# First attention with fp32 probabilities and values, and score products over 64 rows without a stacked tile

## The chip, the cores and the metric

The kernel runs on all 8 cores of one Trainium2 chip. Each core works on its own batch element of x (512 tokens of 128 channels); the cores do not exchange anything. The metric is the device time in microseconds of the slowest core. One execution was profiled, and the profile page and the trace are those of its slowest core (core 3).

## What is computed

A transformer block: an attention with 16 heads of 64 channels and rotary positions plus a Fourier term, a feed-forward with binarised weights, a chunked attention with 16 heads of 8, and the same feed-forward again. Each is applied to a layer norm and added to x. The change touches the first attention, cut here to its core:

```python
qkv = layernorm(x) @ w_qkv.T                  # 16 heads of 64
q, k, v = (to_heads(t) for t in split(qkv, 3))
q = q * cos + rotate_half(q) * sin + fenc     # the same for k
dots = einsum('bhid,bhjd->bhij', q, k) * 64 ** -0.5
attn = softmax(dots)                          # over j, 512 tokens
out = einsum('bhij,bhjd->bhid', attn, v)
x = x + out @ w_out.T + b_out
```

## The kernel before

The five engines run programs written by hand (`pe_program`, `act_program`, `sp_program`, `pool_program`, `dve_program` for TensorE, ScalarE, SyncE's DMA queue, GpSimd and VectorE); each engine executes its instructions in the order written, and semaphores (`wait_ge`, `then_inc`) order the engines among each other.

**Steps and units.** The first attention goes over 8 pairs of heads, one `Step` each (g, 0 to 7), and in each step over 4 units u of 128 queries. A unit has both heads of the pair and all 512 keys: 2 x 4 blocks of 128 x 128 scores, transposed (keys on the partitions, queries on the columns). Work is pipelined: step g projects q and k for step g + 2 (`query`, `key`) and v for g + 1 (`project_v`), runs `by_heads` for its own units, `values` two units later, and `turn_out` and `project_out` for the step before. `finish()` does what is left after step 7.

**fp32 accuracy from fp16 parts.** A factor is held as a high fp16 part and the fp16 rest, and a product is three fp16 matmuls: high x high, high x low, low x high (`three_products`, L73 to L75). For the rotated q and k these are `rot_hi` (ScalarE, L871) and `rot_lo` (GpSimd, L562), with head 0 on partitions 0 to 63 and head 1 on 64 to 127.

**by_heads(g, u)** on TensorE: `shift(…, True)` writes minus the maximum of the scores into the bank (L642, 2 matmuls), `high_products` adds high x high over 64 rows, the two heads in turn (L655, 8 matmuls), `cross_products` adds both mixed products in one matmul over 128 rows (L667, 8 matmuls) from the tile `cross`, in which the high part of one factor lies above the low part of the other. Then `score` computes the untransposed scores for unit u + 2 for their maximum (L681, 2 matmuls), and `shift(…, False)` ends the sum.

**The tile cross** is filled by DMA from SyncE's queue (`stack_half`, L969, 8 DMAs a step), in the same queue as `move_partners` (L959, 8 DMAs a step), which brings the partner rows of the rotation. Unit 0 of a step waits on `stack_in`.

**The probabilities.** ScalarE takes the exponential of the 128 x 1024 scores in place in PSUM (L847) and copies it to fp16 (`pt_hi`, L855); VectorE subtracts the copy from the exponential (`pt_lo`, L1064). v likewise: `v_full` (L878), `v_hi` (L886), `v_lo` (GpSimd, L989).

**values(g, u)** on TensorE multiplies them: for each head and each of 4 key blocks 3 fp16 matmuls (L710 to L712), the probabilities stationary (128 x 128) and v moving (64 columns, and one of ones for the sum of the softmax), 24 a unit.

**Other work of the steps.** VectorE: the maximum (L1056), the cosine product (L1039), `normalise` (L1071, L1073). GpSimd: the rest of the rotation (L541, L553, L556). ScalarE: `copy_full` (L863), which feeds `move_partners`. The transposes of the output are L725 and L744, its projection is L735 (`project_out`) and L754 (`last_output`), both fp32 matmuls. `fill` (L81) are matmuls with no use but activity. `act_later` and `dve_later` prepare constants for the later parts in pieces, one in a step.

Of the kernel before, what the change touches and what calls it, by code (L numbers as in the profile page):

```python
# [14 lines left out]
P = 128  # L15
# [143 lines left out]
class Prepare:  # L159


    def __init__(self, nc, ctx, raw, d, x_all, ident, minus_half, wa, wf, wb, turn_bank, four_bank):
# [51 lines left out]
        self.dve_pieces = {1: 0, 2: 1, 4: 2, 5: 3, 6: 4}  # L214
# [99 lines left out]
    def dve_later(self, dve, piece):  # L314
# [6 lines left out]
        elif piece == 1:  # L321
            dve.wait_ge(self.alpha_reduced, 1)
            dve.tensor_scalar(wf["alpha1"][:], wf["alpha1"][:], 1.0 / DIM, None, ALU.mult)
            dve.tensor_scalar(wb["qk_bias"][:], self.bias_raw[:], BSCALE, None, ALU.mult).then_inc(self.bias_scaled, 1)
            dve.wait_ge(self.bias_scaled, 1)
            for which in range(2):
                dve.tensor_scalar(wb["low_bias"][:, which, :], wb["qk_bias"][:, which, :],
                                  wb["low_rows"][:, which:which + 1], None, ALU.mult)
# [88 lines left out]
def first_attention(nc, ctx, raw, d, x_all, ident, minus_half, banks, wa, wf, wb, f1, between):  # L417
# [11 lines left out]
    HQ = 2  # L429
# [46 lines left out]
    pt_hi_ready = s.sem("pt_hi_ready")  # L476
    pt_split = s.sem("pt_split")
# [80 lines left out]
    def rotated_lo(eng, g, which):  # L558

        eng.wait_ge(rot_hi_ready[which], g.number + 1)  # L560
        at_least(eng, rot_split[which], g.number)
        eng.tensor_tensor(rot_lo[:, g.par(), which, :], cos_part[:, g.par(), which, :],  # L562
                          rot_hi[:, g.par(), which, :], ALU.subtract).then_inc(rot_split[which], 1)

    def pe_program(pe):
# [25 lines left out]
        def query(g):  # L591
# [4 lines left out]
            elif g.first(4):  # L596
                at_least(pe, v_copied, n - 1)
# [27 lines left out]
        def shift(g, u, own):  # L625
# [3 lines left out]
            if own:  # L629
# [4 lines left out]
                if not (g.first() and u < 2):  # L634
                    pe.wait_ge(pt_split, n - 1)
# [12 lines left out]
        def high_products(g, u):  # L648

            par = g.par()  # L650
            q = slice(u * P, (u + 1) * P)
            for j in range(TILES):
                for h in range(HQ):
                    rows = slice(h * A_HEAD, (h + 1) * A_HEAD)
                    pe.matmul(turned[:, u % 2, h, j, :], rot_hi[rows, par, 1, j * P:(j + 1) * P],  # L655
                              rot_hi[rows, par, 0, q], start=False, stop=False, skip_group_check=True)

        def cross_products(g, u):
# [6 lines left out]
            for h in range(HQ):  # L665
# [1351 lines left out]
```

## Time and profile before

| | us |
|---|---|
| median of 3 runs | 197.4 (195.29 to 199.35) |
| the profiled execution, time | 196.34 |
| the profiled execution, span of its slowest core | 194.5 |
| spans of the 8 cores | 189.4 to 194.5 |
| the first attention's steps, from the first shift to the last | 23.7 to 129.4 |

The span runs from the first to the last instruction of the core. A duration of a matmul or a load of weights in the trace includes the time through the pipeline, and several are in flight at once; the distance from one start to the next says how long one keeps the engine. PE is TensorE's matmuls, PEld its loads of the stationary operand, DVE is VectorE, ACT ScalarE, POOL GpSimd, SP and SPq SyncE and its DMA queue. Each row names the line of the kernel, the tile written, then the tiles read.

### The profile page before, as it was taken

How to read it: one execution, taken by the hardware profiler on the slowest of the kernel's cores; microseconds unless marked ns; L12 is line 12 of the kernel's file. 1: busy time of each engine (PE TensorE's matmuls, PEld its weight loads, DVE VectorE, ACT ScalarE, POOL GpSimd, SP SyncE). 2: the span in 40 equal slices, each digit the busy share in tenths (PEclk: the TensorE clock that was granted, in tenths of full speed). 3: DMA queues.
4: the chain of work that ended last, by engine and by line, in shares of the span. 5: the costliest groups of instructions: out<-in, count | busy, mean ns of one | idle time of the engine just before them, and what ended most of it. 6: DMA issues, size and time to landing. Idle time of an engine off the chain costs nothing.

```text
span 194.5 us, 6071 instructions; the slowest of 8 cores (189.4 to 194.5 us)
## 1 busy us (share of the span) xinstructions
PE 169.6 (87%) x2419; PEld 120.8 (62%) x2419; DVE 153.0 (79%) x283; ACT 137.0 (70%) x218; POOL 99.6 (51%) x110
## 2 busy tenths in 40 slices
PE   1998839999689999699998999989997899998675
PEld 1932315758458677377777777869685576565464
DVE  3579938999959999979999898966547988877432
ACT  3134319989959999789999896875559386553583
POOL 0218994797699598597996937000321040202320
PEclk9999999999969999889999999999999999999999
DMA  4798443323332323324143130000000000000001
GB/s 111 216 297 296 111 111 96 86 56 80 89 83 58 80 73 82 81 75 104 49 105 97 30 79 7 3 3 0 3 0 0 3 0 3 2 3 0 0 3 56
DMA packets 11723, 12.81 MB, mean 66 GB/s; under 512 B 3056, under 2 KB 8848, under 8 KB 11568
## 3 DMA queue, kind: packets, MB, share of 16 engines
q1 hardware_dynamic: 11552, 12.17, 23.1%
q8 instruction: 19, 0.31, 0.7%
q10 hardware_dynamic: 144, 0.26, 0.4%
q14 instruction: 8, 0.07, 0.1%
HBM read 4.82 MB, written 0.26 MB: 26 GB/s over the span
## 4 chain that ended last, share of the span: by engine, by line
PE 53%; SPq 17%; DVE 8%; issue 8%; ACT 8%; DMA 4%; POOL 1%; DVEq 0%; ACTq 0%
PE m_banks L667 7%; SPq L969 4%; PE m_banks L642 4%; PE m_banks L710 3%; PE m_banks L1199 3%; SPq L959 3%; PE m_banks L681 3%; DMA ah_cross<-ah_rot_lo 3%; SPq L236 3%; ACT m_banks L847 3%; PE m_banks L73 3%; PE m_banks L712 3%; PE m_banks L81 3%; PE m_banks L711 3%; PE m_banks L735 2%
## 5 line engine op out<-in xcount | busy, mean ns | idle before, releaser
L1056 DVE TENSOR_REDUCE ah_neg_max<-m_banks 128x2 bf16<-128x1024 f32 x32 | 38.8, 1214 | 5.0 <-PE m_banks L681 4.9
L1064 DVE TENSOR_TENSOR ah_pt_lo<-m_banks,ah_pt_hi 128x1024 f16<-128x1024 f32 x32 | 39.0, 1219 | 4.4 <-ACT ah_pt_hi L855 4.2
L847 ACT ACTIVATE m_banks<-m_banks 128x1024 f32<-128x1024 f32 x32 | 32.6, 1020 | 9.1 <-PE m_banks L642 8.9
L855 ACT ACTIVATE ah_pt_hi<-m_banks 128x1024 f16<-128x1024 f32 x32 | 32.8, 1025 | 0.9
L710 PE MATMUL m_banks<-ah_v_hi,ah_pt_hi 128*128 128x65 f16 x256 | 27.8, 198 | 0.1
L711 PE MATMUL m_banks<-ah_v_lo,ah_pt_hi 128*128 128x64 f16 x256 | 27.6, 195 | 0.0
L710 PEld LDWEIGHTS m_banks<-ah_v_hi,ah_pt_hi 128*128 128x128 f16 x256 | 23.7, 99 | 6.2 <-issue 5.5
L712 PE MATMUL m_banks<-ah_v_hi,ah_pt_lo 128*128 128x65 f16 x256 | 27.5, 196 | 0.0
L667 PE MATMUL m_banks<-ah_cross 128*128 128x128 f16 x256 | 20.6, 225 | 6.8 <-DMA ah_cross<-ah_rot_lo 3.6
L711 PEld LDWEIGHTS m_banks<-ah_v_lo,ah_pt_hi 128*128 128x128 f16 x256 | 24.1, 100 | 0.1
L712 PEld LDWEIGHTS m_banks<-ah_v_hi,ah_pt_lo 128*128 128x128 f16 x256 | 24.1, 99 | 0.0
L553 POOL TENSOR_TENSOR ah_sin_part<-ah_sin_part,aw_four 128x512 f32<-128x512 f32 x15 | 19.2, 1277 | 7.8 <-DVE ah_sin_part L1047 6.9
L667 PEld LDWEIGHTS m_banks<-ah_cross 128*128 128x128 f16 x256 | 15.1, 100 | 10.6 <-issue 4.3
L541 POOL TENSOR_TENSOR ah_sin_part<-ah_sin_part,aw_sin 128x512 f32<-128x512 f32 x12 | 15.2, 1268 | 11.7 <-DMA ah_sin_part<-ah_qk_full 11.6
L562 POOL TENSOR_TENSOR ah_rot_lo<-ah_cos_part,ah_rot_hi 128x512 f16<-128x512 f32 x16 | 18.7, 1181 | 4.0 <-ACT ah_rot_hi L871 3.9
L556 POOL TENSOR_TENSOR ah_cos_part<-ah_cos_part,ah_sin_part 128x512 f32<-128x512 f32 x15 | 19.7, 1316 | 1.2
L642 PE MATMUL m_banks<-t_unit,ah_neg_max 64*128 64x256 bf16 x128 | 18.1, 279 | 1.2 <-DVE ah_pt_lo L1064 1.0
L1608 ACT ACTIVATE b_probs_t<-m_banks 128x512 f32<-128x512 f32 x16 | 9.5, 596 | 9.1 <-PE m_banks L1455 9.1
L871 ACT ACTIVATE ah_rot_hi<-ah_cos_part 128x512 f16<-128x512 f32 x16 | 10.0, 628 | 6.0 <-POOL ah_cos_part L556 5.3
L681 PE MATMUL m_banks<-ah_rot_hi 64*128 64x512 f16 x64 | 12.9, 400 | 1.3 <-ACT ah_rot_hi L871 0.7
L1039 DVE TENSOR_TENSOR ah_cos_part<-m_banks,aw_cos 128x512 f32<-128x512 f32 x16 | 10.9, 684 | 2.9 <-PE m_banks L75 2.5
L642 PEld LDWEIGHTS m_banks<-t_unit,ah_neg_max 64*128 64x128 bf16 x128 | 6.3, 93 | 9.9 <-issue 6.9
(218 smaller groups left out, 416.5 us busy)
## 6 DMA issues: line engine op xcount, KB each, us to landing
ah_sin_part<-ah_qk_full SPq DMA_DIRECT2D x48, 64.0 KB, 2.1
ah_cross<-ah_rot_hi SPq DMA_DIRECT2D x32, 64.0 KB, 2.0
ah_cross<-ah_rot_lo SPq DMA_DIRECT2D x32, 64.0 KB, 2.0
p_w_raw<-in_w_a SPq DMA_DIRECT2D x1, 1152.0 KB, 10.9
aw_cos<-in_cos SPq DMA_DIRECT2D x2, 256.0 KB, 5.1
aw_sin<-in_sin SPq DMA_DIRECT2D x2, 256.0 KB, 6.4
aw_wo<-in_wo_a SPq DMA_DIRECT2D x1, 512.0 KB, 9.3
p_w_raw<-in_w_a SPq DMA_DIRECT2D x2, 192.0 KB, 5.9
```

The costliest lines, as they stand in the source:

```text
L553: eng.tensor_tensor(sin_of, sin_of, four[:, which, :], ALU.add).then_inc(sin_steps[which], 1)
L556: eng.tensor_tensor(cos_of, cos_of, sin_of, ALU.add).then_inc(rotated[which], 1)
L642: done = pe.matmul(turned[:, u % 2, h, :, rows], neg_max[rows, u, h:h + 1].to_broadcast([half, P]), unit[rows, rows].unsqueeze(1).to_broad ...
L667: done = pe.matmul(turned[:, u % 2, h, j, :], cross[:, par, 1, h, j * P:(j + 1) * P], cross[:, par, 0, h, q], start=False, stop=False, ski ...
L681: done = pe.matmul(scores[:, h, :], rot_hi[rows, par, 0, q], rot_hi[rows, par, 1, :], start=True, stop=True)
L710: pe.matmul(to[:, 0:HEADCOLS], p_hi, v_hi[:, par, j, h, :], start=(j == 0), stop=False)
L711: pe.matmul(to[:, 0:A_HEAD], p_hi, v_lo[:, par, j, h, :], start=False, stop=False)
L712: done = pe.matmul(to[:, 0:HEADCOLS], p_lo, v_hi[:, par, j, h, :], start=False, stop=(j == TILES - 1))
L847: act.activation(turned[:, u % 2, :, :, :], turned[:, u % 2, :, :, :], ACT.Exp).then_inc(exp_ready, 1)
L855: act.activation(pt_hi[:, u, :, :, :], turned[:, u % 2, :, :, :], ACT.Copy).then_inc(pt_hi_ready, 1)
L1056: dve.tensor_reduce(neg_max[:, u, :], scores[:], AX.X, ALU.max, negate=True).then_inc(max_ready, 1)
L1064: dve.tensor_tensor(pt_lo[:, u, :, :, :], turned[:, u % 2, :, :, :], pt_hi[:, u, :, :, :], ALU.subtract).then_inc(pt_split, 1)
```

## The change

- The exponential is written straight to SBUF as fp32 (`probs`); the fp16 copy `pt_hi` and VectorE's `pt_lo` are gone, with their waits (`pt_split` becomes `exp_ready`).
- v is copied once, as fp32 (`v_own`, `value_own`); `v_full`, `v_hi`, `v_lo` are gone.
- `values` has 8 fp32 matmuls a unit in place of 24 fp16 ones.
- `all_products` replaces `high_products` and `cross_products`: the three kinds of products one after the other, all over 64 rows with the heads in turn, 24 matmuls in place of 16. It waits on `rot_split`. The tile `cross` and `stack_half` with its DMAs are gone. `rotated_lo` now waits for the products of two steps back. Four fill matmuls in the first unit are gone.
- The scale of `alpha1` and of the second attention's biases goes from VectorE's piece 1 to ScalarE's pieces 0 and 1.

```diff
@@ act_later
         if piece == 0:
             act.wait_ge(self.later_in, self.LATER)
+            act.activation(wb["qk_bias"][:], self.bias_raw[:], ACT.Copy, scale=BSCALE).then_inc(self.bias_scaled, 1)
...
         elif piece == 1:
             act.activation(wf["w2"][:], self.w2t_raw[:], ACT.Sign).then_inc(self.signs_ready, 1)
+            act.wait_ge(self.alpha_reduced, 1)
+            act.activation(wf["alpha1"][:], wf["alpha1"][:], ACT.Copy, scale=1.0 / DIM)
+            act.wait_ge(self.bias_scaled, 1)
+            for which in range(2):
+                act.activation(wb["low_bias"][:, which, :], wb["qk_bias"][:, which, :], ACT.Identity,
+                               scale=wb["low_rows"][:, which:which + 1])
@@ rotated_lo
         at_least(eng, rot_split[which], g.number)
+        if not g.first(2):
+            eng.wait_ge(products_ready, 4 * g.number - 4)
@@ shift
                 if not (g.first() and u < 2):
-                    pe.wait_ge(pt_split, n - 1)
+                    pe.wait_ge(exp_ready, n - 1)
@@ in place of high_products and cross_products
+        def all_products(g, u):
...
             if u == 0:
-                pe.wait_ge(stack_in[0], MOVES * (g.number + 1))
-                pe.wait_ge(stack_in[1], MOVES * (g.number + 1))
-            for h in range(HQ):
+                pe.wait_ge(rot_split[0], g.number + 1)
+                pe.wait_ge(rot_split[1], g.number + 1)
+            for of_k, of_q in ((rot_hi, rot_hi), (rot_hi, rot_lo), (rot_lo, rot_hi)):
                 for j in range(TILES):
-                    done = pe.matmul(turned[:, u % 2, h, j, :], cross[:, par, 1, h, j * P:(j + 1) * P],
-                                     cross[:, par, 0, h, q], start=False, stop=False, skip_group_check=True)
+                    for h in range(HQ):
+                        rows = slice(h * A_HEAD, (h + 1) * A_HEAD)
+                        done = pe.matmul(turned[:, u % 2, h, j, :], of_k[rows, par, 1, j * P:(j + 1) * P],
+                                         of_q[rows, par, 0, q], start=False, stop=False, skip_group_check=True)
             done.then_inc(products_ready, 1)
@@ by_heads
             shift(g, u, True)
-            high_products(g, u)
-            if g.first() and u == 0:
-                fill(banks[:, 6, :], 4)
-            cross_products(g, u)
+            all_products(g, u)
@@ values
             if u == 0:
-                pe.wait_ge(v_split, g.number + 1)
-            pe.wait_ge(pt_split, 4 * g.number + u + 1)
+                pe.wait_ge(v_ready, g.number + 1)
+            pe.wait_ge(exp_ready, 4 * g.number + u + 1)
...
-                    p_hi, p_lo = pt_hi[:, u, h, j, :], pt_lo[:, u, h, j, :]
-                    pe.matmul(to[:, 0:HEADCOLS], p_hi, v_hi[:, par, j, h, :], start=(j == 0), stop=False)
-                    pe.matmul(to[:, 0:A_HEAD], p_hi, v_lo[:, par, j, h, :], start=False, stop=False)
-                    done = pe.matmul(to[:, 0:HEADCOLS], p_lo, v_hi[:, par, j, h, :], start=False,
+                    done = pe.matmul(to[:, 0:HEADCOLS], probs[:, u, h, j, :], v_own[:, par, j, h, :], start=(j == 0),
                                      stop=(j == TILES - 1))
@@ exps on ScalarE, in place of exps and probs_hi
-            act.activation(turned[:, u % 2, :, :, :], turned[:, u % 2, :, :, :], ACT.Exp).then_inc(exp_ready, 1)
...
             if not g.first():
                 act.wait_ge(pv_ready, n - 3)
-            act.activation(pt_hi[:, u, :, :, :], turned[:, u % 2, :, :, :], ACT.Copy).then_inc(pt_hi_ready, 1)
+            act.activation(probs[:, u, :, :, :], turned[:, u % 2, :, :, :], ACT.Exp).then_inc(exp_ready, 1)
@@ sp_program, stack_half removed
-        for n in range(1, STEPS + 1):
-            moving = n in range(EARLY, STEPS)
-            stack_half(n - 1, 0, 0)
-            if moving:
-                move_partners(n, 0)
-            stack_half(n - 1, 0, 1)
-            stack_half(n - 1, 1, 0)
-            if moving:
-                move_partners(n, 1)
-            stack_half(n - 1, 1, 1)
+        for n in range(EARLY, STEPS):
+            for which in range(2):
+                move_partners(n, which)
```

## Rows read from the trace of the kernel before

**Rows 1.** The page, parts 1 (busy time by engine) and 4 (chain that ended last).
```profile
PE 169.6 (87%) x2419; PEld 120.8 (62%) x2419; DVE 153.0 (79%) x283; ACT 137.0 (70%) x218; POOL 99.6 (51%) x110
...
PE 53%; SPq 17%; DVE 8%; issue 8%; ACT 8%; DMA 4%; POOL 1%; DVEq 0%; ACTq 0%
```

**Rows 2.** Windows: stretch, length, busy PE, PEld, DVE, ACT, POOL, then clock, DMA.
```profile
29.85:129.37 99.52, 93.00 (x1562) 68.30 (x1560) 90.60 (x115) 89.27 (x122) 72.48 (x68) 0.97 0.27 68
94.05:107.22 13.17, 12.60 (x220) 9.27 (x218) 12.71 (x16) 12.68 (x19) 11.22 (x10) 1.00 0.32 82
78.08:94.05 15.97, 14.03 (x216) 10.22 (x215) 14.28 (x18) 13.90 (x20) 12.22 (x11) 0.89 0.34 86
```

**Rows 3.** Waits of PE: who waited for whom, us in total, times, longest.
```profile
PE m_banks L667 <- DMA ah_cross<-ah_rot_lo: 3.6, 3, 2.1
```

**Rows 4.** Timeline of PE in step 4: start, duration, line, tiles, count.
```profile
87.37 0.22 PE L73 MATMUL m_banks<-aw_w_hi,pn_xt_hi 128*128 128x128 f16 x1
...
88.14 0.28 PE L642 MATMUL m_banks<-t_unit,ah_neg_max 64*128 64x256 bf16 x2
88.26 0.39 PE L655 MATMUL m_banks<-ah_rot_hi 64*128 64x128 f16 x8
88.58 0.62 PE L667 MATMUL m_banks<-ah_cross 128*128 128x128 f16 x8
89.13 0.39 PE L681 MATMUL m_banks<-ah_rot_hi 64*128 64x512 f16 x2
89.36 0.27 PE L642 MATMUL m_banks<-t_unit,ah_neg_max 64*128 64x256 bf16 x2
...
89.56 0.20 PE L710 MATMUL m_banks<-ah_v_hi,ah_pt_hi 128*128 128x65 f16 x1
...
90.29 0.63 PE L725 MATMUL m_banks<-m_ident,ah_heads_out 128*128 128x128 f32 x4
90.86 0.28 PE L642 MATMUL m_banks<-t_unit,ah_neg_max 64*128 64x256 bf16 x2
```

**Rows 5.** The same timeline, the end of step 4 and the start of step 5.
```profile
92.33 1.16 PE L735 MATMUL m_banks<-aw_wo,ah_ot 128*128 128x128 f32 x8
...
93.33 0.19 PE L710 MATMUL m_banks<-ah_v_hi,ah_pt_hi 128*128 128x65 f16 x1
...
94.05 0.38 PE L73 MATMUL m_banks<-pn_xt_hi,aw_w_hi 128*128 128x512 f16 x1
...
94.80 0.28 PE L642 MATMUL m_banks<-t_unit,ah_neg_max 64*128 64x256 bf16 x2
```

**Rows 6.** Groups by line of DVE and ACT: count, busy us, mean ns.
```profile
L1064 DVE TENSOR_TENSOR ah_pt_lo<-m_banks,ah_pt_hi 128x1024 f16<-128x1024 f32 x32 | 39.0, 1219 | 4.4 <-ACT ah_pt_hi L855 4.2
L855 ACT ACTIVATE ah_pt_hi<-m_banks 128x1024 f16<-128x1024 f32 x32 | 32.8, 1025 | 0.9
```

**Rows 7.** Timeline of the start: GpSimd, ScalarE and TensorE in step 0.
```profile
17.22 2.66 POOL L562 TENSOR_TENSOR ah_rot_lo<-ah_cos_part,ah_rot_hi 128x512 f16<-128x512 f32 x2 [0.74 <-ACT ah_rot_hi L871]
...
26.18 0.60 ACT L863 ACTIVATE ah_qk_full<-m_banks 128x512 f32<-128x512 f32 x1 [3.06 <-DVE ah_cos_part L1039]
...
28.22 0.61 PE L667 MATMUL m_banks<-ah_cross 128*128 128x128 f16 x8 [3.03 <-DMA ah_cross<-ah_rot_hi]
```

**Rows 8.** Groups by line of PEld, loads of the stationary operand: mean ns.
```profile
L710 PEld LDWEIGHTS m_banks<-ah_v_hi,ah_pt_hi 128*128 128x128 f16 x256 | 23.7, 99 | 6.2 <-issue 5.5 <-DVE ah_pt_lo L1064 0.5
L735 PEld LDWEIGHTS m_banks<-aw_wo,ah_ot 128*128 128x128 f32 x32 | 3.9, 191 | 1.7 <-ACT ah_ot L892 1.7
L1469 PEld LDWEIGHTS m_banks<-b_probs_t,t_v_cols 128*32 128x32 f32 x128 | 2.5, 108 | 1.9 <-issue 0.3
```

**Rows 9.** Timeline between 131.0 and 131.3 us: TensorE from idle.
```profile
131.11 0.30 PEld L754 LDWEIGHTS m_banks<-aw_wo,ah_ot 128*128 128x128 f32 x2 [0.48 <-issue]
131.14 0.35 PE L754 MATMUL m_banks<-aw_wo,ah_ot 128*128 128x128 f32 x1 [0.39 <-ACT ah_ot L892]
```

**Rows 10.** Timeline of PE after step 7: the first output projection.
```profile
131.14 1.58 PE L754 MATMUL m_banks<-aw_wo,ah_ot 128*128 128x128 f32 x12 [0.39 <-ACT ah_ot L892]
```

More of the change, by code:

```diff
@@ L320, in dve_later @@
                               apply_absolute_value=True).then_inc(self.alpha_reduced, 1)
[L321 to L328, printed above, removed]
         elif piece < 4:
@@ L435, in first_attention @@
     rot_lo = s.sb("rot_lo", [P, 2, 2, SEQ], F16)
-    cross = s.sb("cross", [P, 2, 2, HQ, SEQ], F16)
     qk_full = s.sb("qk_full", [P, 2, SEQ], F32)
-    v_full = s.sb("v_full", [P, SEQ], F32)
-    v_hi = s.sb("v_hi", [P, 2, TILES, 2, HEADCOLS], F16)
-    v_lo = s.sb("v_lo", [P, 2, TILES, 2, A_HEAD], F16)
+    v_own = s.sb("v_own", [P, 2, TILES, 2, HEADCOLS], F32)
     unit = between.unit
     neg_max = s.sb("neg_max", [P, UNITS, HQ], BF16)
-    pt_hi = s.sb("pt_hi", [P, UNITS, HQ, TILES, P], F16)
-    pt_lo = s.sb("pt_lo", [P, UNITS, HQ, TILES, P], F16)
+    probs = s.sb("probs", [P, UNITS, HQ, TILES, P], F32)
     inv_sum = s.sb("inv_sum", [P, 2 * HQ], F32)
@@ L646, in shift @@
                 done.then_inc(turned_ready, 1)
[L648 to L652, printed above, removed]
-                for h in range(HQ):
[L654 to L658, printed above, removed]
+        def all_products(g, u):
             par = g.par()
@@ L918, in step @@
             exps(g, 2)
-            probs_hi(g, 2)
             if last.there() and nxt.there():
                 copy_out(last)
-            if nxt.there():
-                value_hi(nxt)
             exps(g, 3)
@@ L960, in move_partners @@
                              qk_full[other, which, :]).then_inc(partners_in[which], 16)
-        def stack_half(n, which, half):
-            at_least(sp, products_ready, 4 * (n - 1))
-            of, ready = ((rot_hi, rot_hi_ready), (rot_lo, rot_split))[half]
-            sp.wait_ge(ready[which], n + 1)
-            to = half if which == 0 else 1 - half
-            for h in range(HQ):
-                sp.dma_start(cross[to * A_HEAD:(to + 1) * A_HEAD, n % 2, which, h, :],
-                             of[h * A_HEAD:(h + 1) * A_HEAD, n % 2, which, :]).then_inc(stack_in[which], 16)
         prep.sp_loads(sp)
         between.sp_loads(sp)
-        for n in range(1, STEPS + 1):
-            moving = n in range(EARLY, STEPS)
-            stack_half(n - 1, 0, 0)
-            if moving:
-                move_partners(n, 0)
-            stack_half(n - 1, 0, 1)
-            stack_half(n - 1, 1, 0)
-            if moving:
-                move_partners(n, 1)
-            stack_half(n - 1, 1, 1)
-    def pool_program(pool):
-        def value_lo(g):
-            pool.wait_ge(v_hi_ready, g.number + 1)
-            pool.tensor_tensor(v_lo[:, g.par(), :, :, :].rearrange("p t h c -> p (t h) c"),
-                               v_full[:].rearrange("p (a c) -> p a c", c=A_HEAD),
-                               v_hi[:, g.par(), :, :, 0:A_HEAD].rearrange("p t h c -> p (t h) c"),
-                               ALU.subtract).then_inc(v_split, 1)
+        for n in range(EARLY, STEPS):
+            for which in range(2):
+                move_partners(n, which)
+    def pool_program(pool):
         def add_out(g):
@@ L1010, in step @@
                     rotate(pool, which, later)
-            if nxt.there():
-                value_lo(nxt)
         prep.norm.pool_rstd(pool, 0)
@@ L1056, in maxima @@
             dve.tensor_reduce(neg_max[:, u, :], scores[:], AX.X, ALU.max, negate=True).then_inc(max_ready, 1)
-        def probs_lo(g, u):
-            n = 4 * g.number + u
-            dve.wait_ge(pt_hi_ready, n + 1)
-            if not g.first():
-                dve.wait_ge(pv_ready, n - 3)
-            dve.tensor_tensor(pt_lo[:, u, :, :, :], turned[:, u % 2, :, :, :], pt_hi[:, u, :, :, :],
-                              ALU.subtract).then_inc(pt_split, 1)
         def normalise(g, half):
@@ L1082, in step @@
                     times_cos(later, u, slot)
-                if u == 0 and last.there():
-                    probs_lo(last, 3)
-                if u == 1:
-                    probs_lo(g, 0)
                 maxima(g, u + 2)
```

46 lines of the change are left out of this document (13 added, 33 removed).

## The prediction

> **What bounds the kernel now.** I read the page's busy shares and its chain of waits first [rows 1]: TensorE is busy for 87% of the span and holds 53% of the chain that ended last; the SyncE queue holds 17%. A share over the whole span doesn't say which engine a step waits for, so next comes the table by windows [rows 2]. The stretch from 29.85 us (the key projection in step 0) to 129.37 us (the last transposes of step 7) is 99.52 us long. In the quiet step 5 (13.17 us) VectorE has 12.71 us of work, ScalarE 12.68 and TensorE 12.60: three engines are full at once. The step from 78.08 us took 15.97 us at a granted clock of 0.89; the waits [rows 3] put 3.6 us in all on DMA into the stacked tile.
>
> Busy TensorE time overlaps and hides drains, so I cost TensorE by the distance between starts. One unit in step 4 [rows 4]: shift at 88.14, high products at 88.26, cross products at 88.58, scores at 89.13, second shift at 89.36, values at 89.56, the next work at 90.29. So `by_heads` takes 1.42 us and `values` 0.73 us (24 fp16 matmuls, 30 ns each). A value projection is 0.77 (87.37 to 88.14), the transposes 0.57 (90.29 to 90.86), `project_out` 1.00 (92.33 to 93.33, eight records), a query or key projection about 0.75 (94.05 to 94.80) [rows 4, 5]; I take 0.74, which other steps show.
>
> TensorE's own work between 29.85 and 129.37: 11 projections of q and k 8.1, 7 of v 5.4, 6 groups of transposes 3.4, 4 `project_out` 4.0, the small fp32 work of step 7 1.3 (ten records at 0.111 and a switch, an estimate), four fill matmuls 0.9, 31 `by_heads` 43.6 (31 x 1.42, less 0.4 for the last two, which have no scores), 29 `values` 21.2. Sum 87.9. The other 11.6 us of the 99.5 are waits and matmuls at half clock after waits. That is all that freeing the other engines and dropping the DMAs can give in this stretch.
>
> **The change, part by part.**
>
> *ScalarE, VectorE, GpSimd.* The fp16 copy of the probabilities goes (32 x 1025 ns), so does the subtraction on VectorE (32 x 1219 ns) [rows 6]; also the fp16 copy of v and its low half. Each of ScalarE and VectorE loses over 4 us of a 13.17 us step [rows 2, 6]. What moves from VectorE to ScalarE (a scale of alpha and three tiny bias operations) falls into this new free time. Neither engine can then hold TensorE; the cover for all of it is TensorE's longer step. The exponential still takes one ScalarE pass of about 1 us, and its reader, `values`, comes two units later.
>
> *Cross products.* Before: 0.12 shift, 0.32 for eight high products (64 rows, alternating halves of the array), 0.55 for eight cross products over 128 rows [rows 4]. The eight high records last 0.39 us with ends, each some 0.22, so they start 25 ns apart on average, 55 ns a pair; the rest of the 0.32, 0.10, is the switch to 128 rows, and the 0.55 (8 x 56 ns) holds another 0.10 for the switch back. After: 24 products over 64 rows, 12 pairs x 55 = 0.67 us, no switch. So 0.87 becomes 0.67: 0.20 us gained a unit. Bounds: 0 if a switch stays for another reason, 0.20 if none does; I take 0.20.
>
> *Stacking DMAs.* The 64 stack copies leave SyncE's queue. `cross_products` no longer waits for them; `all_products` waits for `rot_split`, which GpSimd makes one step ahead. In step 0 that is ready at 19.88 (17.22 + 2.66), while the first cross product ran at 28.22 after 3.03 us of waiting for a DMA [rows 7]. What is late next there is the key projection: it needs `full_copied`, which ScalarE finishes at 26.78 (26.18 + 0.60) [rows 7]. So it starts at about 26.8 where it started at 29.85: 3.05 us gained, not more. The new wait of `rotated_lo` (products of two steps back) is met when it is reached; behind it on GpSimd are the rotations, and for them the wait is no longer than for `rot_hi`, which had the same condition.
>
> *Values in fp32.* Eight matmuls a unit, 128 x 128 probabilities stationary, 65 columns moving. Here is the price that decides. `project_out` and `last_output` are fp32 with a 128 x 128 stationary operand: each matmul leaves two load and two matmul records (four matmuls, eight records), and eight records take 1.00 us to the next work, 0.111 each and 0.11 for a first load that nothing hides [rows 5]. Their moving operand has 128 columns, ours 65, so the question is whether 0.111 is set by the load or by the columns. Two rows speak for the load. First, an fp32 load of 128 columns lasts 191 ns and one of 32 columns 108 [rows 8]: 0.86 ns a column, so 110 ns for 128 columns apart from what is fixed; the fp16 load of 128 columns lasts 99. Second, where the queue of loads starts from idle, the first matmul record appears at 131.14, and two loads from 131.11 together last 0.30 us with 0.19 for one [rows 8, 9]: the second starts 0.11 us after the first, not when the matmul has entered. So a load holds its path for 0.105 to 0.111 us (the lower by the rounding of 0.30 and 0.19), and with two loads a matmul the 16 records need 16 x 0.111 = 1.78 us however few columns move. For the first load I add 0.07 (between 0 and the 0.11 of `project_out`): 1.85 us, 1.12 more than the 0.73 of now. Bounds: 1.68 (16 x 0.105) and 1.89 by the load; 0.96 if columns set the pace (60 ns a record, twice the 30 of fp16); 2.66 if load and matmul don't overlap (16 x (110 + 56), the matmul at 65 of 128 columns). `project_out` excludes the last as far as equal lengths can: its loads and matmuls do overlap.
>
> The page "TensorE: Matmul & The Clock Gate" of the Trainium skill, section "Weight-path perf modes", says that the fast weight load isn't used for fp32. That speaks against this change; the trace agrees, with 191 ns against 99 for a load [rows 8]. By its section "Back-to-back issue gap" alone (columns / 2.4 GHz + 2.5 ns) a pass of 65 columns would take 30 ns, two passes 59 ns; that would be the first rival's pace.
>
> **The sum**, against the profiled execution (span 194.5, time 196.34, below the median of 197.4 but within 195.29 to 199.35). Work in the stretch: 87.9 - 31 x 0.20 + 29 x 1.12 = 87.9 - 6.2 + 32.5 = 114.2 us. Waits that stay: 1.5 (0 to 4; a `project_out` that waits for the transposed output, the starts of steps). From 26.8 it ends at 142.5, where it ended at 129.37: +13.1. After it, three more `values` (3 x 1.12 = 3.4), less the 0.39 us wait for the copied transposes [rows 10] and some 0.3 of other waits that longer `values` now cover: +2.7. The rest of the program isn't touched. In all +15.8: span 210.3, time 212.1. I predict 212 us.
>
> **The rivals.**
>
> *The moving columns set the pace, not the load (faster).* `values` then takes 0.96 + 0.07 = 1.03 us, +0.30 a unit. Work 87.9 - 6.2 + 8.7 = 90.4; with shorter steps the waits are larger, say 4 us, so it ends at 26.8 + 94.4 = 121.2, 8.2 us earlier; the tail gives 0.2 more. 188 us. It speaks for this that the 0.111 us comes from matmuls with 128 moving columns, where both explanations give the same; against it the spacing of two loads from idle [rows 9]. The point from which it decides: with 4 us of waits, 26.8 + 87.9 - 6.2 + 4 + 32x less 0.7 in the tail equals the old 129.4 at x = 0.55 us a unit, that is `values` of 1.28 us or 76 ns a record; below 68 ns it is faster by over 2%. Chance 0.08.
>
> *The load hides partly, and gains and losses cancel.* From 68 to 83 ns a record the time is within 2% (by the same sum, 32 x 0.12 us either way). No row shows such a value. With what lies above, up to 100 ns: chance 0.04, of which 0.03 within 2%.
>
> *Load and matmul in sequence.* 2.66 us a unit, 0.81 more than forecast, 32 x 0.81 = 26: 238 us. Against it the `project_out` rows. Chance 0.03.
>
> *A new wait instead of the old ones*: `all_products` waits for GpSimd's low halves at step starts, as it did for the DMA, 1 to 2 us in six steps, with perhaps half clock after it: 218 to 224 us. Against it: GpSimd has 11.22 us in a step of 13.17 [rows 2], loses the value operation, and the step grows to about 16. Chance 0.05.
>
> *Nothing but the forecast*: chance 0.80, with its own range 207 to 217 from 1.68 to 1.89 us a unit (-5.4 and +1.3), a cross gain of 0 (+6.2, unlikely in full) and waits of 0 to 4 (-1.5 and +2.5).
>
> The range 206 to 219 leaves out the faster rival and most of the partial one, and holds a little of the new wait. Two per cent is about what a measurement of this kernel can tell from no change. Faster 0.08, same 0.03, slower 0.89.
>
> **What would show each step.** Right: load records of `values` 0.11 us apart, about 191 ns long; a quiet step of about 16 us in place of 13.17; ScalarE and VectorE below 9 us of work in it, and TensorE gaps near nothing; the 24 products in 0.67 us with the scores right behind; the key projection of step 0 near 26.8. Wrong: `values` records 60 ns apart (then the time falls below 190); a gap before the first products of a step; products at 56 ns each and not each pair (+0.67 us a unit, 233 us); a granted clock below that of now in the quiet steps.

## The result and the profile after

The changed kernel takes **210.0 us** (median of 10 runs; the kernel before 197.3 in 10 runs beside it): the ratio is 1.067, 95% interval 1.062 to 1.072. Slower by 12.7 us, where 212 us (+15.8 on the profiled execution) was forecast. Two of the ten runs took 232 us, with two cores at a granted clock of 0.87; the ratio and its interval leave such slow runs out. The profiled execution took 209.93 us, with a span of 208.1 on core 2; the eight cores lie between 206.2 and 208.1.

The page of the kernel after, its busy shares and its chain of waits by engine, against [rows 1]:

```profile
PE 192.1 (92%) x2415; PEld 151.0 (73%) x2415; DVE 118.4 (57%) x247; ACT 103.6 (50%) x182; POOL 91.7 (44%) x102
PE 79%; DVE 9%; DMA 4%; issue 3%; ACT 2%; SPq 2%; POOL 1%; DVEq 0%; ACTq 0%
```

TensorE is now 79% of the chain of waits, where it was 53% beside the 17% of the SyncE queue. The windows of the same kernel, the stretch from the first key projection to the last transposes, then quiet step 5 (columns: stretch and its length; busy us of PE, PEld, DVE, ACT, POOL, each with its count; granted clock; DMA share; GB/s), against [rows 2]:

```profile
26.37:140.91 114.54, 114.41 (x1577) 95.99 (x1577) 59.07 (x80) 58.01 (x88) 67.66 (x63) 1.00 0.12 30
97.36:113.41 16.05, 16.05 (x216) 13.38 (x217) 8.19 (x11) 8.50 (x13) 10.39 (x10) 1.00 0.14 35
```

TensorE is busy for all but 0.13 us of a stretch of 114.54. The quiet step takes 16.05 us for 13.17, and VectorE and ScalarE have 8.19 and 8.50 us of work in it for 12.71 and 12.68. One unit of step 4 in the timeline of PE, against [rows 4]:

```profile
89.79 0.28 PE L634 MATMUL m_banks<-t_unit,ah_neg_max 64*128 64x256 bf16 x2
89.91 0.39 PE L651 MATMUL m_banks<-ah_rot_hi 64*128 64x128 f16 x8
90.13 0.39 PE L651 MATMUL m_banks<-ah_rot_lo,ah_rot_hi 64*128 64x128 f16 x8
90.36 0.39 PE L651 MATMUL m_banks<-ah_rot_hi,ah_rot_lo 64*128 64x128 f16 x8
90.58 0.38 PE L665 MATMUL m_banks<-ah_rot_hi 64*128 64x512 f16 x2
90.81 0.28 PE L634 MATMUL m_banks<-t_unit,ah_neg_max 64*128 64x256 bf16 x2
91.02 2.00 PE L690 MATMUL m_banks<-ah_v_own,ah_probs 128*128 128x65 f32 x16
92.86 0.61 PE L703 MATMUL m_banks<-m_ident,ah_heads_out 128*128 128x128 f32 x4
```

`values` runs from 91.02 to 92.86: 1.84 us where it took 0.73. The 24 products take 0.67 us (89.91 to 90.58), and the scores follow at once. After step 7 `values` stands behind fp32 work over all 128 rows. The timelines there, first PE, then PEld:

```profile
140.91 0.66 PE L703 MATMUL m_banks<-m_ident,ah_heads_out 128*128 128x128 f32 x4
141.41 1.90 PE L690 MATMUL m_banks<-ah_v_own,ah_probs 128*128 128x65 f32 x16
143.14 1.55 PE L732 MATMUL m_banks<-aw_wo,ah_ot 128*128 128x128 f32 x12
...
150.33 0.38 PE L144 MATMUL m_banks<-m_ident,f_normed 128*128 128x128 f32 x2
```

```profile
141.30 1.86 PEld L690 LDWEIGHTS m_banks<-ah_v_own,ah_probs 128*128 128x128 f32 x16
```

Eight matmuls of the code leave 16 loads and 16 matmul records. The loads last 1.86 us together and 192 ns one by one (below), so they start (1.86 - 0.19) / 15 = 0.111 us apart. Here the first load lies under the transposes and `values` takes 1.73 us (141.41 to 143.14), 0.108 a record; behind the shift it takes 1.84, 0.11 more for a first load that nothing hides. The costliest groups of the page, for the loads against [rows 8]:

```profile
L690 PE MATMUL m_banks<-ah_v_own,ah_probs 128*128 128x65 f32 x512 | 63.4, 277 | 0.0
L690 PEld LDWEIGHTS m_banks<-ah_v_own,ah_probs 128*128 128x128 f32 x512 | 59.6, 192 | 3.1
L988 DVE TENSOR_REDUCE ah_neg_max<-m_banks 128x2 bf16<-128x1024 f32 x32 | 39.2, 1224 | 28.2 <-PE m_banks L665 28.1
```

The start, in the timeline of POOL, DVE, ACT and PE of the kernel after, against [rows 7]:

```profile
17.73 2.66 POOL L554 TENSOR_TENSOR ah_rot_lo<-ah_cos_part,ah_rot_hi 128x512 f16<-128x512 f32 x2 [0.74 <-ACT ah_rot_hi L843]
...
24.43 0.54 DVE L271 SCALAR_TENSOR_TENSOR aw_w_lo<-p_w_raw,aw_w_hi 128x384 f16<-128x384 f32 x1
...
25.67 0.60 ACT L835 ACTIVATE ah_qk_full<-m_banks 128x512 f32<-128x512 f32 x1 [2.05 <-DVE ah_cos_part L971]
...
26.37 0.38 PE L73 MATMUL m_banks<-pn_xt_hi,aw_w_hi 128*128 128x512 f16 x1
```

The operation of L271, ahead of the cosine product that the copy waits for, is this one in the timeline of DVE of the kernel before:

```profile
23.93 1.56 DVE L271 SCALAR_TENSOR_TENSOR aw_w_lo<-p_w_raw,aw_w_hi 128x384 f16<-128x384 f32 x1
```

The key projection starts at 26.37, 3.5 us earlier than at 29.85, right behind the copy that ends at 26.27. From there the whole difference of the spans adds up: -3.5 at the start; 114.54 for 99.52 in the stretch, +15.0; from the last transposes of step 7 to the first transposes of the feed-forward 9.42 us (140.91 to 150.33) for 7.51, +1.9; the rest 57.8 for 57.6, +0.2. Together +13.6, and 208.1 less 194.5 is 13.6. This compares the slowest core of one execution with the slowest of the other, and at the start that matters. The wait of 3.03 us in [rows 7] was core 3's alone: the seven other cores of the kernel before waited there for at most 1.2 us and have this projection at 26.1 to 27.4, the eight cores of the kernel after at 24.4 to 26.4. By the medians of the cores the start gained 1.7 us.

### The profile page after: what moved, and what is told of

Its sections match the earlier page's. It is cut to its first block, busy times and chain, and to the rows that moved or that the text cites. A ratio compares the mean times of both kernels' runs of the same rounds, so it can differ in the third digit from the quotient of the medians.

```text
span 208.1 us, 5860 instructions; the slowest of 8 cores (206.2 to 208.1 us)
## 1 busy us (share of the span) xinstructions
PE 192.1 (92%) x2415; PEld 151.0 (73%) x2415; DVE 118.4 (57%) x247; ACT 103.6 (50%) x182; POOL 91.7 (44%) x102
## 4 chain that ended last, share of the span: by engine, by line
PE 79%; DVE 9%; DMA 4%; issue 3%; ACT 2%; SPq 2%; POOL 1%; DVEq 0%; ACTq 0%
PE m_banks L690 29%; PE m_banks L651 10%; PE m_banks L634 6%; DMA aw_sin<-in_sin 4%; PE m_banks L665 3%; PE m_banks L81 3%; PE m_banks L1115 3%; PE m_banks L73 3%; PE m_banks L75 3%; PE m_banks L74 3%; PE m_banks L713 2%; PE m_banks L732 2%; PE m_banks L1360 2%; PE m_banks L703 2%; PE m_banks L1385 2%
## 5 line engine op out<-in xcount | busy, mean ns | idle before, releaser
L690 PE MATMUL m_banks<-ah_v_own,ah_probs 128*128 128x65 f32 x512 | 63.4, 277 | 0.0
L690 PEld LDWEIGHTS m_banks<-ah_v_own,ah_probs 128*128 128x128 f32 x512 | 59.6, 192 | 3.1
L827 ACT ACTIVATE ah_probs<-m_banks 128x1024 f32<-128x1024 f32 x32 | 32.7, 1021 | 19.3 <-PE m_banks L634 19.1
L835 ACT ACTIVATE ah_qk_full<-m_banks 128x512 f32<-128x512 f32 x12 | 7.2, 597 | 20.8 <-PE m_banks L75 18.5
L651 PE MATMUL m_banks<-ah_rot_hi,ah_rot_lo 64*128 64x128 f16 x256 | 12.4, 216 | 0.0
L651 PE MATMUL m_banks<-ah_rot_hi 64*128 64x128 f16 x256 | 12.4, 216 | 0.0
L651 PE MATMUL m_banks<-ah_rot_lo,ah_rot_hi 64*128 64x128 f16 x256 | 12.4, 216 | 0.0
L1711 DVE TENSOR_REDUCE b_neg_max<-m_banks 128x4 bf16<-128x512 f32 x16 | 10.7, 684 | 1.8 <-PE m_banks L1360 1.8
L129 POOL TENSOR_TENSOR f_rstd<-f_var_eps,m_minus_half 128x2 f32<-128x2 f32 (+1 forms) x5 | 3.2, 649 | 18.3 <-DVE f_var_eps L123 18.3
L1106 ACT ACTIVATE f_hidden<-m_banks,m_b,m_alpha 128x256 f32<-128x256 f32 (+1 forms) x20 | 8.8, 520 | 3.6 <-PE m_banks L1096 3.6
```

The lines of the kernel that those rows point to most:

```text
L651: done = pe.matmul(turned[:, u % 2, h, j, :], of_k[rows, par, 1, j * P:(j + 1) * P], of_q[rows, par, 0, q], start=False, stop=False, skip_ ...
L690: done = pe.matmul(to[:, 0:HEADCOLS], probs[:, u, h, j, :], v_own[:, par, j, h, :], start=(j == 0), stop=(j == TILES - 1))
L827: act.activation(probs[:, u, :, :, :], turned[:, u % 2, :, :, :], ACT.Exp).then_inc(exp_ready, 1)
L1711: dve.tensor_reduce(neg_max[:, v % 2, :], scores[:, v % 2, :, :], AX.X, ALU.max, negate=True).then_inc(max_ready, 1)
```

## The experiments

**1. What sets the pace of an fp32 matmul.** Two kernels change one size of `values` each. The first makes 64 of the 128 probability columns stationary, the second moves 33 of the 65 columns of the values:

```
-  done = pe.matmul(to[:, 0:HEADCOLS], probs[:, u, h, j, :], v_own[:, par, j, h, :], ...
+  done = pe.matmul(to[0:P // 2, 0:HEADCOLS], probs[:, u, h, j, 0:P // 2], v_own[:, par, j, h, :], ...   (e3)
+  done = pe.matmul(to[:, 32:HEADCOLS], probs[:, u, h, j, :], v_own[:, par, j, h, 32:HEADCOLS], ...      (e4)
```

> The changed kernel with 64 of the 128 columns of each probability block as stationary operand of the value matmuls: half of the queries' outputs are left out, the number of matmuls and the 65 moving columns stay. If the fp32 load sets the pace of 0.111 us a record, it falls to about 0.06 (load 54 ns, moving pass 54 ns), the 16 records take about 1.0 us, TensorE loses 0.8 us a unit or 26 us in all, and with some new waits the time is 185 to 189 us. If the pace comes from a fixed cost of an fp32 matmul or from its moving columns, the records stay 0.111 us apart and the time at 210 us.

> The changed kernel with 33 moving columns in the value matmuls (channels 32 to 63 and the column of ones) in place of 65: half of the channels are left out. If the load sets the pace, the records stay 0.111 us apart and the time within 0.5 us of the changed kernel (210 us). If moving columns count at all, for instance because load and matmul are partly in sequence, the 16 records of a unit get shorter: by 16 x 27 ns = 0.43 us a unit, 14 us in all, 196 us.

Measured: 187.59 us with 64 stationary columns (0.954 of before, 0.945 to 0.962), and 209.83 us with 33 moving columns (1.067, 1.057 to 1.077). The timeline of PE with 64 stationary columns, `values` and what follows it:

```profile
61.40 1.15 PE L690 MATMUL m_banks<-ah_v_own,ah_probs 128*64 128x65 f32 x16
62.48 0.39 PE L73 MATMUL m_banks<-pn_xt_hi,aw_w_hi 128*128 128x512 f16 x1
```

Its loads, in the timeline of PEld:

```profile
61.40 1.01 PEld L690 LDWEIGHTS m_banks<-ah_v_own,ah_probs 128*64 128x64 f32 x16
```

The same with 33 moving columns:

```profile
67.34 1.97 PE L690 MATMUL m_banks<-ah_v_own,ah_probs 128*128 128x33 f32 x16
69.15 0.38 PE L73 MATMUL m_banks<-pn_xt_hi,aw_w_hi 128*128 128x512 f16 x1
```

Sixteen records take 1.08 us (61.40 to 62.48) in the one and 1.81 (67.34 to 69.15) in the other, where the changed kernel needs 1.84. Half the stationary columns take away 41% of the time, half the moving columns 2%. The load sets the pace, and the rival of the moving columns is out. The load of 64 columns lasts 137 ns in the page of the first, the load of 128 columns 192: 55 ns for 64 columns, 0.86 a column. The loads of 64 columns start (1.01 - 0.14) / 15 = 0.058 us apart, those of 128 columns 0.111. The Trainium skill, page "TensorE: Matmul & The Clock Gate", section "LDWEIGHTS (loading the stationary operand)", gives stationary columns / 1.2 in ns, 53 ns for 64 columns and 107 ns for 128; the pace of these fp32 loads, 0.058 and 0.111 us, agrees within 0.005 us.

**2. The two halves of the change alone.** e1 is the kernel before with the products part only (24 products over 64 rows, no stacked tile, no stacking DMAs); e2 is the changed kernel with the stacked tile and its DMAs put back, so it has the values part only.

```
 def by_heads(g, u):            # e1, on the kernel before; e2 undoes it on the kernel after
     shift(g, u, True)
-    high_products(g, u)
-    if g.first() and u == 0:
-        fill(banks[:, 6, :], 4)
-    cross_products(g, u)
+    all_products(g, u)
```

> The products part alone: 24 products over 64 rows, no stacked tile and no stack DMAs, and probabilities and values as before in three fp16 products. My theory: the products part is a gain by itself. The key projection of step 0 starts near 26.8 in place of 29.85 (-3.0), the long steps from 50.42 and 78.08 lose their waits and the half clock after them (some -5), and TensorE's 0.20 us a unit gives little more, since ScalarE and VectorE have about 12.7 us of work in a step: -8 us, a ratio of 0.96 (0.95 to 0.97). Rival A: the two full engines hold everything but the start: -3 us, 0.985. Rival B: TensorE alone sets the steps, so its 0.20 us a unit comes on top: -14 us, 0.93.

> The other part alone: fp32 probabilities and values, cross products over 128 rows with the stacked tile and its DMAs as before. Theory: TensorE's work between the key projection of step 0 and the last transposes is 87.9 + 29 x 1.11 = 120.1 us, with nearly no waits left, because a step of 16.7 us hides the stack DMAs; from 29.85 it ends near 150.5, the tail adds 2.7: +24 us, a ratio of 1.12 (1.11 to 1.13). Rival: the DMA waits of the kernel before stay (5 us more with the half clock after them): 1.145.

Measured: e2 217.73 us (1.108, 1.100 to 1.116), e1 194.02 (0.988, 0.980 to 0.997). Values alone cost 20.8 us over the 196.92 of the kernel before beside it, where 24 were expected; 1.108 lies just below the expected 1.11 to 1.13. The stretch from the key projection of step 0 to the last transposes came out as expected, 120.2 us for 120.1.

With TensorE as the pace, dropping the stacked tile gives 217.73 - 210.01 = 7.7 us by the medians. Core 0 of both kernels shows where: its stretch is 120.21 us in e2 (26.79 to 147.00) and 114.55 in the changed kernel (25.21 to 139.76), 5.7 us less where 6.2 was counted for the products, and its start is 1.6 us earlier. The slowest cores differ by more, 217.2 - 208.1 = 9.1 us, 3.4 of it at the start (29.81 and 26.37). But 2.6 of the 3.4 were lost before the query projection, which no stacked tile holds up (26.12 and 23.48): there the slowest core of e2 ran nine fill matmuls, and its granted clock was 0.56 from 22.20 to 26.12.

In the kernel before, the same edit gives only 2.9 us: the expectation of 0.96 missed, and the number is near that of rival A. The start gave less than expected. On the slowest core of e1 the key projection is at 26.01, as it should be, but by the medians of the eight cores it moved only from 26.9 to 26.4. More was lost inside the steps, in a chain of events where VectorE ends step 2 and TensorE begins step 3. The timeline of PE, of DVE and of POOL of e1:

```profile
64.71 0.28 PE L642 MATMUL m_banks<-t_unit,ah_neg_max 64*128 64x256 bf16 x2 [3.10 <-DVE ah_pt_lo L1036]
...
59.16 1.66 DVE L271 SCALAR_TENSOR_TENSOR aw_w_lo<-p_w_raw,aw_w_hi 128x384 f16<-128x384 f32 x1
60.74 1.23 DVE L323 TENSOR_SCALAR m_alpha<-m_alpha 128x4 f32<-128x4 f32 x1
61.88 0.16 DVE L324 TENSOR_SCALAR m_qk_bias<-p_bias_raw 128x8 f32<-128x8 f32 x1
62.08 1.36 DVE L327 TENSOR_SCALAR m_low_bias<-m_qk_bias,m_low_rows 128x4 f32<-128x4 f32 x2
63.35 1.21 DVE L1036 TENSOR_TENSOR ah_pt_lo<-m_banks,ah_pt_hi 128x1024 f16<-128x1024 f32 x1
...
59.13 1.27 POOL L554 TENSOR_TENSOR ah_cos_part<-ah_cos_part,ah_sin_part 128x512 f32<-128x512 f32 x1
60.35 1.59 POOL L539 TENSOR_TENSOR ah_sin_part<-ah_sin_part,aw_sin 128x512 f32<-128x512 f32 x1
62.02 1.26 POOL L551 TENSOR_TENSOR ah_sin_part<-ah_sin_part,aw_four 128x512 f32<-128x512 f32 x1
```

And the same operations in the timeline of DVE of the kernel before, where GpSimd was idle from 63.76 to 65.99:

```profile
63.90 0.55 DVE L271 SCALAR_TENSOR_TENSOR aw_w_lo<-p_w_raw,aw_w_hi 128x384 f16<-128x384 f32 x1
64.37 0.16 DVE L323 TENSOR_SCALAR m_alpha<-m_alpha 128x4 f32<-128x4 f32 x1
64.63 0.36 DVE L327 TENSOR_SCALAR m_low_bias<-m_qk_bias,m_low_rows 128x4 f32<-128x4 f32 x2
```

The operations on four columns a row took 0.16 us (L323) and 0.36 (the two of L327). They take 1.23 and 1.36 when a GpSimd operation is under way at their start, and L323 ends with it (60.74 + 1.23 = 61.97, 60.35 + 1.59 = 61.94). L271 grows from 0.55 to 1.66 beside the GpSimd operation before and ends 0.42 after it. In all 1.11 + 1.07 + 1.00 = 3.2 us of VectorE, and the next probabilities' low half is late by that: TensorE stands still for 3.10 us. On every core of e1 L323 takes 1.23 or 1.24 us, on every core of the kernel before 0.15 or 0.16, and TensorE's longest wait for `pt_lo` in e1 is 1.9 to 3.1 us. The Trainium skill, page "SBUF — State Buffer", section "Who interferes with whom", says that VectorE and GpSimd share one pair of ports; when VectorE's instruction needs it too, in a 2-port mode or with two inputs in SBUF beside a GpSimd read, whichever starts second waits for the whole instruction of the other. The rows agree for L323 and L271; which mode VectorE was in no row shows. The windows of e1, the stall and what follows it (columns as above):

```profile
61.20:64.70 3.50, 0.41 (x2) 0.02 (x1) 3.46 (x6) 2.50 (x4) 3.34 (x4) 1.00 0.00 0
64.70:67.20 2.50, 2.36 (x46) 1.76 (x47) 2.47 (x5) 0.28 (x1) 2.11 (x2) 0.77 0.00 0
```

After the 3.1 us without a matmul the granted clock was 0.77 in the next 2.5 us: some of it went at the lower of the two levels, 1.2 GHz.

**3. The small pieces moved off VectorE.** e7 is e1 with the scale of alpha and the bias operations on ScalarE, as in the change; e9 is the changed kernel with them back on VectorE.

```
-        self.dve_pieces = {1: 0, 2: 1, 4: 2, 5: 3, 6: 4}
+        self.dve_pieces = {1: 0, 4: 2, 5: 3, 6: 4}      # e7; e9 the other way
 (and the four operations of piece 1 from dve_later to act_later)
```

> The run with the products part alone, and with it the move of the scale of alpha and of the biases from VectorE to ScalarE; probabilities and values stay in three fp16 products. In the products-only run the longest gap of TensorE in a step (3.1 us at 61.6 us, matmuls at half clock after it) waits for the VectorE subtraction, which stands behind four tiny bias operations that took 4.2 us beside GpSimd's rotation. Theory: these pieces are what cost the products-only run its gain in step 2; without them the gap and the half clock after it go, some 4 us: 190 us, a ratio to before of 0.966 (0.955 to 0.977). Rival: VectorE and ScalarE are full anyway, the stall comes back one or two operations later, and the time stays at 193 to 194 us, 0.988.

> The changed kernel with the scale of alpha and the bias operations back on VectorE, as before the change. Theory: VectorE has 8 of 16 us of work in a step and nothing on TensorE waits for it soon, so the time stays within 0.5 us of the changed kernel (210 us). Rival: the tiny operations, up to 1.2 us each beside GpSimd, delay a maximum and open a gap at TensorE as in the products-only run: +2 to 4 us.

Measured: e7 191.17 us (0.977, 0.974 to 0.981), at the upper edge of what was expected, and e9 209.99 (1.071, 1.064 to 1.078). In e9 L323 lasts 1.23 us too, and nothing is lost, since VectorE has 8.19 us of work in a step of 16. In e7 all cores keep a granted clock of 1.000, the 3.1 us stall is gone, and the longest wait of PE for `pt_lo` is now 0.6 to 1.6 us, by core. So the stall was one reason why e1 gave little. What remains fits three engines that are nearly full, as far as busy time shows it; no run freed one of them with the splits kept. From 50 to 127 us of e7 TensorE is busy for 69.4 us of the 77.0, VectorE for 71.4, ScalarE for 69.8. e7 keeps every split of the kernel before and is 2.3% faster than it.

**4. The order of the products.** The 24 products alternate between the halves of the array. e6 groups them four by four within each kind, e8 twelve by twelve:

```
-  for of_k, of_q in (...):  for j in range(TILES):  for h in range(HQ):
+  for of_k, of_q in (...):  for h in range(HQ):  for j in range(TILES):     (e6)
+  for h in range(HQ):  for of_k, of_q in (...):  for j in range(TILES):     (e8)
```

> The changed kernel with the order of the two inner loops of the 24 products exchanged: four products of one head (one half of the rows), then four of the other. Same matmuls, same count. If products of the two row halves run beside each other only where they alternate, four in a row of the same half take 56 ns each: 24 x 56 = 1.34 us in place of 0.67, less what overlaps at the changes of half; up to +0.67 us a unit, 21 us in all: 220 to 231 us. If the short distance of 28 ns is a property of 64-row matmuls, whatever their order, the time stays at 210 us.

> The changed kernel with all 12 products of one head (one half of the rows) and then all 12 of the other. With four and four the 24 products still took 0.67 us. Theory: TensorE runs the two halves as two streams of 56 ns a matmul each, and loads and matmuls waiting behind start early if their half is free; with 12 in a row the second head's products can't all start early, so the group takes between 0.67 and 1.34 us, I expect near 1.2 and +15 us or so: 222 to 228 us. Rival: the distance of 28 ns is a property of 64-row matmuls: 0.67 us again and 210 us.

Measured: e6 210.75 us (1.078, 1.066 to 1.089), with 0.67 us for the 24 products (64.16 to 64.83) as before. The 220 us and more of its expectation missed; its other branch has the number, 210 us, but not the reason, as e8 shows. e8 223.69 (1.144, 1.137 to 1.151). The timeline of PE of e8 within one unit:

```profile
63.57 0.38 PE L651 MATMUL m_banks<-ah_rot_hi 64*128 64x128 f16 x4
63.80 0.38 PE L651 MATMUL m_banks<-ah_rot_lo,ah_rot_hi 64*128 64x128 f16 x4
64.02 0.22 PE L651 MATMUL m_banks<-ah_rot_hi,ah_rot_lo 64*128 64x128 f16 x1
64.03 0.23 PE L651 MATMUL m_banks<-ah_rot_hi 64*128 64x128 f16 x1
64.08 0.22 PE L651 MATMUL m_banks<-ah_rot_hi,ah_rot_lo 64*128 64x128 f16 x1
...
64.93 0.28 PE L634 MATMUL m_banks<-t_unit,ah_neg_max 64*128 64x256 bf16 x2
```

The first eight of head 0 run alone, 56 ns apart; head 1 starts at 64.03, when four of head 0 are left, and the two go side by side. Products and scores take 1.36 us (63.57 to 64.93), where the changed kernel needs 0.90 (89.91 to 90.81): 0.46 more, 14.7 us in 32 units, and 13.7 were measured. So each half of the array (64 of the 128 rows) goes at 56 ns a matmul, the halves run at once, and a matmul for the free half starts early when it stands four behind, not when it stands twelve behind. The 0.67 us of the forecast (12 pairs x 55 ns) holds for this reason, and in fours the order is free.

**5. What the bound would be with cheap values.** If the time is lost on the fp32 loads alone, fp16 without a split must give it back. e5 and e5b (the same kernel again) keep one fp16 copy of probabilities and values and leave the low halves out:

```
-    v_own = s.sb("v_own", [P, 2, TILES, 2, HEADCOLS], F32)
-    probs = s.sb("probs", [P, UNITS, HQ, TILES, P], F32)
+    v_own = s.sb("v_own", [P, 2, TILES, 2, HEADCOLS], F16)
+    probs = s.sb("probs", [P, UNITS, HQ, TILES, P], F16)
```

> The changed kernel with the probabilities and v stored as fp16 in place of fp32, still unsplit and in eight matmuls a unit: the low parts are left out. It prices the type alone. Theory: eight records a unit, 0.03 us apart, so values takes about 0.3 us in place of 1.84 and TensorE's step falls from 16.0 to about 9.9 us; then GpSimd, with about 10.5 us in a step, and the chain of projection, partner DMAs and rotation set the step at 11 to 12 us: 170 to 178 us. Rival: what TensorE is freed of reappears as waits elsewhere (ScalarE, VectorE), and the time stays above 185 us.

> The unsplit fp16 run again on the same chip, for the comparison with the run beside it: 174.2 us, a ratio to before of 0.89.

Measured: e5 174.24 us (0.891, 0.883 to 0.899), e5b 174.63 (0.883, 0.876 to 0.889). The timeline of PE of e5, `values` and the transposes:

```profile
63.35 0.42 PE L690 MATMUL m_banks<-ah_v_own,ah_probs 128*128 128x65 f16 x8
63.61 0.63 PE L703 MATMUL m_banks<-m_ident,ah_heads_out 128*128 128x128 f32 x4
```

`values` takes 0.26 us, 1.58 less than in fp32; 32 x 1.58 = 50.6 us, and 35.8 came (210.01 to 174.24). The rest went into new waits. The window of one step of e5b:

```profile
53.24:64.01 10.77, 9.12 (x181) 6.33 (x177) 8.25 (x12) 8.50 (x16) 10.38 (x10) 1.00 0.21 51
```

GpSimd is busy for 10.38 of 10.77 us, TensorE for 9.12. A row of the waits of e5 (engine and what it waits for: us in all, times, longest) and the chain of waits in its page point the same way:

```profile
ACT ah_rot_hi L843 <- POOL ah_cos_part L546: 17.0, 10, 3.3
PE 32%; POOL 30%; issue 15%; DVE 8%; ACT 6%; DMA 4%; SPq 2%; POOLq 0%; DVEq 0%; ACTq 0%
```

ScalarE waits for the rotations that GpSimd makes, and GpSimd holds 30% of the chain, for 1% in the changed kernel. So GpSimd's chain is the pace of these steps, as far as busy time and waits show it. That is not shown by an experiment: no run made GpSimd's part shorter, and VectorE waits as long for TensorE's scores (17.7 us).

**6. The price of the low half of v.** In that bound TensorE has room, so e10 adds the low half of v again (made by VectorE, eight more fp16 matmuls a unit), and e11 only moves the first such operation ahead of the second rotation products of step 1:

```
+                    pe.matmul(to[:, 0:HEADCOLS], probs[:, u, h, j, :], v_own[:, par, j, h, :], ..., stop=False)
+                    done = pe.matmul(to[:, 0:A_HEAD], probs[:, u, h, j, :], v_rest[:, par, j, h, :], start=False, ...)
 at the start of the VectorE program:
         maxima(at(0), 0)
+        value_rest(at(0))         # e11; in e10 it stands after maxima(at(0), 1)
         times_both(at(1), 1, "k")
```

> The run with fp16 probabilities and v, unsplit, and with it the low half of v as a second fp16 tile (one VectorE operation a step), so that values has 16 fp16 matmuls a unit, 8 of them of the low half; the low half of the probabilities stays left out. Theory: in the unsplit run GpSimd has 12.5 us of work in a step of 13 and TensorE waits for the rotation, so 0.25 us more of TensorE a unit (8 us in all) is mostly hidden: +0 to +2 us on its 174.2 us, 174 to 176.5. Rival: TensorE still sets the pace there, and its 8 us come on top: 182 us.

> The run with v in two fp16 parts, with the first low half of v computed ahead of the second k rotation's products on VectorE instead of behind the second maximum. In the run before, the fill matmuls at the start waited 3.9 us for it and ran at half clock, so the start was late by almost 5 us. Theory (GpSimd and the rotation set the steps, the added TensorE work is mostly hidden): with the start back, the time is 175.5 to 178 us, at most 3 us above the unsplit fp16 run (174.6). Rival (TensorE's 8 us all count): it stays at 181 us or above.

Measured: e10 181.90 us (0.919, 0.909 to 0.929), a miss by 5 us and near the 182 of its rival, though for another reason; e11 175.84 (0.896, 0.888 to 0.903). The timeline of PE of e10 at the start:

```profile
25.83 3.96 PE L81 MATMUL m_banks<-pn_xt_hi,aw_w_hi 128*128 128x512 f16 x9 [3.92 <-DVE ah_v_rest L989]
29.63 0.38 PE L73 MATMUL m_banks<-pn_xt_hi,aw_w_hi 128*128 128x512 f16 x1
```

The wait for `v_rest` stands ahead of nine fill matmuls, which then came 3.92 us after the work before them and took 3.80 us at a granted clock of 0.50; the projection behind them came at 29.63, where e5b has it at 24.79. Moved earlier, the operation costs next to nothing: 175.84 us for 174.24 and 174.63 without the low half, on other chips, and ratios of 0.896 for 0.891 and 0.883. Little room is left then: from 40 to 110 us TensorE is busy for 66.5 us of the 70.0 in e11, for 61.9 in e5b. In e5, e5b, e10 and e11 the probabilities are rounded to fp16.

## Why the prediction was right, and where a size was off

- **The values' price** (1.85 us a unit): measured 1.84. The argument from the distance of two loads [rows 9] and from the load durations [rows 8] was the right one; the stationary and moving sizes taken apart show it. The rival of the moving columns (188 us) and that of load and matmul in sequence (2.66 us a unit) are out, as is the partial one.
- **The products** (0.67 us, 0.20 gained): measured 0.67, and 0.20 between e2 and the changed kernel too (88.55 to 89.42 in e2's step 4, 0.87). Its mechanism, two halves at once with 56 ns each, is shown by e8.
- **The freed engines**: 8.50 and 8.19 us in the quiet step, below 9 as forecast; the step 16.05 for "about 16". ScalarE took the moved pieces without effect (e9).
- **No new wait**: all idle time of TensorE in the stretch is 0.13 us together, on each of the eight cores; the rival of 218 to 224 us is out.
- **Mis-sized, waits that stay** (1.5 us): the stretch has 0.13 us without a busy TensorE. It is 114.54 us long, where 114.2 of work and 1.5 of waits were forecast (115.7).
- **Mis-sized, the start** (3.05 us gained): 3.5. The copy that I took as fixed at 26.78 ended at 26.27, since ScalarE waited for VectorE 1 us less before it, 2.05 for the 3.06 of [rows 7]. On VectorE it is L271 that took 0.54 us for 1.56. GpSimd's operation beside it ended 0.07 us after L271 began (24.50), where in the kernel before it had begun only 0.12 us earlier (23.81); e1, which keeps the low half of v on GpSimd, has 1.56 again. So a freed engine gave here what I had left out. The 3 us hold for the slowest cores alone: I took the profiled core's wait as that of the kernel, and the median core gained 1.7. That the number fits is luck in part.
- **Mis-sized, the tail** (+2.7): +1.9. I took 1.12 for each of the last three `values`; two cost 1.00, since they stand behind fp32 work that hides their first load (1.73 for 0.73). The first costs 0.46 (1.73 us to the next work for 1.27, 129.87 to 131.14 with the wait of [rows 10] in it). That makes 2.5, and some 0.5 of waiting after the last output projection went (1.39 + 0.22 us from it to the feed-forward for 1.51 + 0.63).

So the sum is off by -1.2 in the stretch, -0.4 at the start, -0.8 in the tail and +0.2 in the rest: the 2.2 us between 15.8 and 13.6. Mostly these are waits that went away further than I allowed. A longer `values` covers the starts of steps as it covers the tail, and I had counted that cover only in the tail. By the medians of ten runs the kernel lost 12.7 us, since the execution that I added to lies 0.9 us below the median of the kernel before.

The prediction said that 11.6 us of waits in the stretch were "all that freeing the other engines and dropping the DMAs can give". Nearly all of them went here, but only since TensorE became the one full engine and paid 32 us for it. The products part with its DMAs alone (e1) gave 2.9 us, start included, far below that bound.

## What to carry to other kernels

Price an fp32 matmul by its stationary columns and count two loads for it: 0.108 to 0.111 us a load at 128 stationary columns, however few columns move (whether the values as the stationary operand would be cheaper was not tried). Where three engines are full, freeing two of them pays only if the third doesn't get the work: here 1.1 us a unit on the third outweighed 2.2 us a unit on the others and 64 DMAs. The way out was the cheaper type without its second half: one fp16 copy of the probabilities with v in two parts takes 0.896 of the time before, at the price of rounding the probabilities; of the kernels measured here that keep all splits, e7 is the fastest (0.977).

## What the runs showed of the hardware

- Tiny VectorE operations with 4 columns a row took 1.23 us in place of 0.16 when a GpSimd operation ran at their start (all cores of e1; 1.23 in e9 too). I had counted them as nothing.
- The halves of the array run as two queues of 56 ns a matmul; grouping by four costs nothing, by twelve 0.46 us a unit (e6, e8).
- An fp32 load overlaps the matmuls over the same 128 rows: a record takes 0.108 to 0.111 us, and half the moving columns change that by 2% (e4).
- In the profiled execution TensorE was busy for 114.4 of 114.5 us at a granted clock of 1.00, on all eight cores at once.
